# A three-layer interaction tower on one core: picks split inside the first phase, early evacuations moved, x stores moved from SyncE to ScalarE

### Which function is being tuned?

```python
    for i in range(3):                     # LAYER_SIZE = [200, 200, 200]
        z = jnp.einsum('bmd,bnd->bmnd', x, hidden).reshape(B, -1, D)
        cur = jnp.einsum('bcd,co->bod', z, Ws[i]) + bs[i][None, :, None]
        cur = jax.nn.relu(cur)
        if i != 2:
            hidden, direct = (cur[:, :100, :], cur[:, 100:, :])
        else:
            direct = cur
            hidden = cur
        finals.append(direct)
    result = jnp.sum(jnp.concatenate(finals, axis=1), axis=-1)
    ...
    e = jnp.stack([tbl_0[ids[:, 0]], ..., tbl_38[ids[:, 38]]], axis=1)   # (512, 39, 32)
    h = jnp.concatenate([tower(e), dense_ctx], axis=1)
    h = jnp.maximum(h @ W_top1 + b_top1, 0.0)
    h = jnp.maximum(h @ W_top2 + b_top2, 0.0)
    y = h @ W_top3
```

### What does the change do?

The picks of the second block are split: the ones for its three-times tile and its first granule run inside the first granule of (B,-3), the others stay ahead of (B,-2). The evacuations of (B,-3) and (B,-2) move to later places, and SyncE issues two of the four hidden stores of each, ScalarE the other two. SyncE no longer issues stores of x, apart from its part of sub-chunk 0; ScalarE issues them a quarter at a time, at places given by X_QUARTERS. SyncE's list of loads for (A,0) is put in another order.

```diff
--- before.py
+++ after.py
@@ -94,10 +94,10 @@
 
 
 STORE_AT = {"B": 13, "A": 24}
-EARLY_EVAC = {("B", -3): (-2, 0), ("B", -2): (-1, QB), ("B", -1): (0, QB + 2), ("A", 0): (1, QB + 1),
+EARLY_EVAC = {("B", -3): (-2, QB), ("B", -2): (0, QB), ("B", -1): (0, QB + 2), ("A", 0): (1, QB + 1),
               ("C", BLOCKS - 1): (BLOCKS, QB + QA + 2)}
-EARLY_STORE = {("B", -3): (-2, 0), ("B", -2): (-1, QB), ("B", -1): (0, QB + 4), ("A", 0): (1, QB + 3)}
-SHARED_STORE = {("B", -3): 3, ("B", -2): 2}
+EARLY_STORE = {("B", -3): (-2, QB), ("B", -2): (0, QB), ("B", -1): (0, QB + 4), ("A", 0): (1, QB + 3)}
+SHARED_STORE = {("B", -3): 2, ("B", -2): 2}
 EARLY_USER = {("B", 0): ("B", -3), ("A", 0): ("B", -2), ("C", 1): ("B", -1), ("C", BLOCKS): ("A", BLOCKS - 1)}
 EARLY_ACC = {("B", -2): "A", ("B", -1): "C", ("C", BLOCKS): "A"}
 
@@ -163,6 +163,8 @@
     LAST = {"A": QA - 1, "B": QB - 1, "C": QA - 1}
     TURNS = {turn_at(c, n): c * SUBS + n for c in range(CHUNKS) for n in range(SUBS)}
     DOUBLES = {(turn_at(c, 0)[0], turn_at(c, 0)[1] - 2): c for c in range(1, CHUNKS)}
+    X_QUARTERS = {(i, o + 2 + 2 * pb): (n, pb) for (i, o), n in TURNS.items() if n > 1 for pb in range(4)}
+    X_QUARTERS.update({at: (1, pb) for pb, at in enumerate([(-2, QB + 1), (-1, QB + 1), (0, QB + 1), (0, QB + 3)])})
     FETCHES = {fetch_at(c, f): (c, f) for c in range(1, CHUNKS) for f in range(F)}
 
     with ExitStack() as ctx:
@@ -353,12 +355,6 @@
             sp.wait_ge(ones_ready, 2)
             sp.dma_start(pick, pick_in).then_inc(pick_loaded, 16)
 
-            def store_x(n, quarters):
-
-                sp.wait_ge(x_turned, n + 1)
-                for dst, src in x_quarters(n, quarters):
-                    sp.dma_start(dst, src).then_inc(x_stored, 16)
-
             def load_shifted(i):
 
                 if not exists("B", i):
@@ -458,25 +454,20 @@
             load_shifted(-1)
             load_shifted(0)
             store_shared("B", -3)
-            store_x(1, (0,))
+            repeat_x("A", 0)
             load_pair("A", 0, 0)
             load_pair("A", 0, 1)
-            repeat_x("A", 0)
-            store_x(1, (1,))
+            load_pair("A", 0, 2)
             store_shared("B", -2)
-            load_pair("A", 0, 2)
             load_pair("A", 0, 3)
             load_extra("A", 0)
             load_pair("A", 0, 4)
-            store_x(1, (2, 3))
             for i in range(BLOCKS + 1):
                 if i:
                     repeat_x("A", i + 1)
                     load_pair("A", i, 4)
                 for p in range(4):
                     load_pair("C", i, p)
-                    if (i, 4) in TURNS:
-                        store_x(TURNS[i, 4], (p,))
                 load_shifted(i + 1)
                 if i == 0:
                     repeat_x("A", 1)
@@ -485,8 +476,6 @@
                 load_pair("C", i, 4)
                 for p in range(4):
                     load_pair("A", i + 1, p)
-                    if (i, 16) in TURNS:
-                        store_x(TURNS[i, 16], (p,))
                 load_extra("A", i + 1)
                 if i == BLOCKS - AHEAD:
                     sp.wait_ge(x_turned, CHUNKS * SUBS)
@@ -663,6 +652,11 @@
                             store_hidden(kind, j)
                     if (i, o) in DOUBLES:
                         double_fields(DOUBLES[i, o])
+                    if (i, o) in X_QUARTERS:
+                        n, pb = X_QUARTERS[i, o]
+                        act.wait_ge(x_turned, n + 1)
+                        for dst, src in x_quarters(n, (pb,)):
+                            act.dma_start(dst, src).then_inc(x_stored, 16)
                     if o == QB - 1:
                         spread_x("A", i, 0)
                     if o == QB + G - 1:
@@ -884,9 +878,9 @@
                 for t in range(n):
                     pe.matmul(acc["B"][:, 0, 0:2 * UNITS], weights[:, t, 0:P], weights[:, t, :], start=True, stop=True)
 
-            def pick_block(b):
+            def pick_tiles(b, tiles):
                 three = T0 + b
-                for t in (three, *range(T0)):
+                for t in tiles:
                     last = pe.matmul(pick_ps[t][0:PICK, :], pick[:, min(t, T0), :], x_flat[:, b * COLS:(b + 1) * COLS],
                                      start=True, stop=True)
                     if t in (three, TG - 1, 2 * TG - 1, T0 - 1):
@@ -904,7 +898,7 @@
             unused_matmuls(2)
             pe.wait_ge(pick_loaded, 16)
             pe.wait_ge(x_flat_copied, 1)
-            pick_block(0)
+            pick_tiles(0, (T0, *range(T0)))
             unused_matmuls(3)
 
             def granule(kind, i, q):
@@ -927,6 +921,11 @@
                     for u, w, k_high, k_low in tiles:
                         pe.matmul(halves[:, e, 0:2 * UNITS], zh[0:k_high, s, u, e * P:(e + 1) * P],
                                   weights[0:k_high, w, :], start=(q == 0 and u == 0), stop=False)
+                if key == ("B", -3, 0):
+
+                    pe.wait_ge(z_done, Z[key])
+                    pe.wait_ge(x_three_copied, 1)
+                    pick_tiles(1, (T0 + 1, *range(TG)))
                 if key in LOWP:
                     pe.wait_ge(low_pool, LOWP[key])
                 else:
@@ -955,8 +954,7 @@
                     if (kind, i, q) == ("B", -2, 0):
 
                         pe.wait_ge(z_done, Z["B", -3, QB - 1])
-                        pe.wait_ge(x_three_copied, 1)
-                        pick_block(1)
+                        pick_tiles(1, range(TG, T0))
                     if exists(kind, i):
                         granule(kind, i, q)
                     if (i, o) == (BLOCKS, max(DVE_LOW)):
```

### What did one profiled run look like?

The page is one execution under the profiler, slowest core; times in us unless marked ns, Lnnn a source line. Parts: engine busy times, 40 slices in busy tenths (PEclk is TensorE's granted clock), DMA queues, the critical chain, the costliest instruction groups (busy, mean ns, idle before and its releaser), DMA issues.

```text
span 2693.4 us, 50440 instructions
## 1 busy us (share of the span) xinstructions
PE 2636.8 (98%) x17797; PEld 2615.9 (97%) x17797; DVE 1968.0 (73%) x2733; ACT 1533.0 (57%) x2287; POOL 2157.2 (80%) x1378
## 2 busy tenths in 40 slices
PE   2999999999999999999999999999999999999999
PEld 2999999999999999999999999999999999999997
DVE  4677777777777777778777777777777777777774
ACT  4555555555555555555555555555565555555553
POOL 6878988977888888877888888887877877877772
PEclk9999999999999999999999999999999999999999
DMA  4444444445444444445444434434444434434340
GB/s 164 133 130 130 129 112 129 129 119 136 128 113 129 127 113 129 127 113 138 131 115 128 126 114 129 127 111 132 135 114 130 124 112 130 124 112 130 103 122 26
DMA packets 330357, 329.97 MB, mean 123 GB/s; under 512 B 196862, under 2 KB 222388, under 8 KB 329995
## 3 DMA queue, kind: packets, MB, share of 16 engines
q1 hardware_dynamic: 186279, 307.40, 38.1%
q10 hardware_dynamic: 138768, 16.74, 4.0%
q0 software_dynamic: 5056, 2.60, 0.7%
HBM read 305.64 MB, written 20.97 MB: 121 GB/s over the span
## 4 chain that ended last, share of the span: by engine, by line
PE 94%; POOL 4%; issue 2%; DVE 0%; ACT 0%; DMA 0%; POOLq 0%; DVEq 0%; ACTq 0%
PE acc_C L928 26%; PE acc_A L928 26%; PE acc_C L936 15%; PE acc_A L936 15%; PE acc_B L928 6%; PE acc_B L936 3%; POOL z_low L527 2%; POOL x_gathered L508 1%; PE x_spread L949 0%; PE acc_B L983 0%; PE acc_A L949 0%; ACT z_high L583 0%; DMA x_gathered<-tbl,idx 0%; DVE z_full L755 0%; DMA idx<-ids 0%
## 5 line engine op out<-in xcount | busy, mean ns | idle before, releaser
L527 POOL TENSOR_TENSOR z_low<-z_full,z_high 128x768 fp32r<-128x768 f32 (+3 forms) x1216 | 2006.5, 1675 | 472.1 <-ACT z_high L583 458.4
L583 ACT ACTIVATE z_high<-z_full 128x768 fp32r<-128x768 f32 (+3 forms) x1216 | 928.8, 775 | 432.7 <-PE acc_C L936 138.1
L788 DVE TENSOR_TENSOR z_full<-x_spread,hidden_repeated 128x768 f32<-128x768 f32 x896 | 822.8, 948 | 200.7 <-issue 199.6
L928 PE MATMUL acc_A<-weights,z_high 128*128 128x400 f32 (+1 forms) x4044 | 865.2, 347 | 1.5 <-ACT z_high L583 1.5
L928 PE MATMUL acc_C<-weights,z_high 128*128 128x400 f32 (+1 forms) x3920 | 837.6, 347 | 0.1
L928 PEld LDWEIGHTS acc_A<-weights,z_high 128*128 128x128 f32 (+1 forms) x4044 | 692.3, 190 | 2.1 <-ACT z_high L583 2.1
L928 PEld LDWEIGHTS acc_C<-weights,z_high 128*128 128x128 f32 (+1 forms) x3920 | 670.0, 189 | 0.3 <-ACT z_high L583 0.3
L936 PEld LDWEIGHTS acc_A<-weights,z_low 128*128 128x128 f32 (+1 forms) x4044 | 556.0, 191 | 4.9 <-POOL z_low L527 3.4
L936 PE MATMUL acc_A<-weights,z_low 128*128 128x200 f32 (+1 forms) x4044 | 555.9, 271 | 2.1 <-POOL z_low L527 2.1
L936 PEld LDWEIGHTS acc_C<-weights,z_low 128*128 128x128 f32 (+1 forms) x3920 | 539.5, 190 | 1.4 <-POOL z_low L527 1.1
L936 PE MATMUL acc_C<-weights,z_low 128*128 128x200 f32 (+1 forms) x3920 | 537.9, 271 | 0.4 <-POOL z_low L527 0.4
(11 more groups left out here) (95 smaller groups left out, 609.9 us busy)
## 6 DMA issues: line engine op xcount, KB each, us to landing
hidden_repeated<-hidden_dram_B SPq DMA_DIRECT2D x320, 240.0 KB
hidden_repeated<-hidden_dram_A SPq DMA_DIRECT2D x320, 240.0 KB
x_shifted<-x_transposed_dram SPq DMA_DIRECT2D x61, 819.0 KB
x_repeated<-x_transposed_dram SPq DMA_DIRECT2D x128, 360.0 KB
hidden_dram_A<-hidden_transposed ACTq DMA_DIRECT2D x256, 32.0 KB
hidden_dram_B<-hidden_transposed ACTq DMA_DIRECT2D x251, 32.0 KB
x_repeated<-x_transposed_dram SPq DMA_DIRECT2D x128, 60.0 KB
x_three_times<-x_transposed_dram SPq DMA_DIRECT2D x61, 117.0 KB
```

Source lines behind the costliest of these rows:

```text
L527: pool.tensor_tensor(zl[0:k, s, 0:n, :], full_of(*key)[0:k, 0:n, :], zh[0:k, s, 0:n, :].bitcast(f32), ALU.subtract).then_inc(low_pool, 1)
L583: act.activation(zh[0:k, s, 0:n, :], full_of(*key)[0:k, 0:n, :], ACT.Copy).then_inc(zh_done, 1)
L788: dve.tensor_tensor(full_of(*key), xps[:, 0:J, :], hr[:, k % HR_SLOTS, q % 2, :].unsqueeze(1).to_broadcast([P, J, COLS]), ALU.mult).then_i ...
L928: pe.matmul(halves[:, e, 0:2 * UNITS], zh[0:k_high, s, u, e * P:(e + 1) * P], weights[0:k_high, w, :], start=(q == 0 and u == 0), stop=False)
```

### What were the times without the change?

| | us |
|---|---|
| median of 3 runs | 2694.32 (2694.01 to 2694.56) |
| the profiled execution's own time | 2695.27 |
| its span in the profile | 2693.4 |
| TensorE (PE) busy | 2636.8 (98%) |
| GpSimd (POOL) busy | 2157.2 (80%) |
| VectorE (DVE) busy | 1968.0 (73%) |
| ScalarE (ACT) busy | 1533.0 (57%) |
| mean granted TensorE clock | 0.998 of full speed |

### What did the forecast say?

TensorE, busy 98% of the span, was taken as the bound, so only the start could give time back. +1 us at (B,0) and 4.9 us in (A,0) made about 6 us late: 2700.5 us, between 2692 and 2709.

### Faster or slower?

Change in run time: +0.67%.

The changed kernel takes 2711.86 us (2710.51 to 2712.6) against 2694.16 us for the kernel before: a ratio of 1.0067, 95% interval 1.0054 to 1.008. It is slower by 17.7 us, about three times the forecast loss of 6 us.

A forecast was written before the change was run, and what follows sets the result against it.

The forecast's parts named there:

- forecast loss of 6 us: At (B,1): +1 us at (B,0) plus 4.9 us in (A,0), a late start that a full TensorE never makes up.
- The start: Up to (B,1) at 107.16 us: the only stretch that can give time back; (B,1) starts about 6 us late.
- the early picks: Ahead of (B,-2): with the later evacuation of (B,-3) they remove a 1.31 us wait; (B,-2) ends about 5 us earlier.
- the load of x_repeated: Ahead of (B,0): ScalarE waits for it until 80.59 us, so the gain in (B,-2) doesn't reach the end.
- ScalarE's extra issues: First granules of (A,0): two x quarters (3.6 us) and two hidden stores (1.3 us), 4.9 us, nearly all a TensorE wait.
- The sum: Start up to (B,1): +1 us at (B,0) plus 4.9 us in (A,0), about 6 us late.
- The regrouping by itself: At the start: about 5 us won in (B,-2) doesn't reach the end, as (B,0) waits for ScalarE and x_repeated.
- The step that failed: After the start: later x quarters add 1.8 us each to ScalarE, several slots ahead; nothing to a few us lost.
- SyncE's relief: SyncE issuing fewer stores: buys nothing, as TensorE doesn't wait for its loads there.

### Why the direction was right and the size was wrong

The main cause: ScalarE takes up nothing that stands behind a DMA in its list until that DMA is issued, and the change gives it 240 x stores of about 0.5 us each. With all of them back on SyncE and the rest of the change kept (the split picks, the later evacuations, the new order of loads: the regrouping), the kernel took 2696.82 us where the kernel before took 2692.92 and the changed one 2711.86; the timeline of TensorE puts 17.17 - 1.95 = 15.2 of the 17.2 us of the loss on these stores.

**The start came out near its size, in part by luck.** The forecast was that the early picks end (B,-2), the second phase, about 5 us sooner, that this gain stops at the load of x_repeated, that (B,0) starts 1 us late, and that ScalarE's extra issues cost another 4.9 us in (A,0), nearly all as a wait of TensorE: 6 us at (B,1). (B,-2) ended about 4 us sooner; TensorE then waited 4.88 us for (B,-1), because ScalarE had issued two hidden stores and an x quarter ahead of it. (B,0) started 1.54 us late and (B,1) 6.14 us late, so 4.60 us were lost between them, but not as forecast. (A,0) took 24.01 us instead of 18.16, 5.85 us more. Some 1.9 of them are the clock: two of its granules took 5.41 instead of 3.51 us, as the granted clock was 0.50 of full speed from 96.1 to 99.5 us. TensorE's waits with a row of their own come to 2.65 us there. (B,0) up to the start of (A,0) took 1.25 us less, because the stretch at clock 0.50 that it had before (81.2 to 88.0 us) was gone; a phase B at full clock takes 4.10 us. The sum had no term for the clock, and these two effects of it work against each other, so that 4.60 came close to 4.9 is in part chance.

**The regrouping by itself buys nothing**, as forecast. It moved (B,-2) up by 2.2 us, but ScalarE then waited 4.75 us for x_repeated and got it at 80.42 us, where it had it at 80.59 before. Its small loss, a ratio of 1.0013 with an interval of 1.0003 to 1.0022, wasn't split further.

**The step that failed** was "later x quarters add 1.8 us each to ScalarE, which there runs several slots ahead; I expect nothing to a few us from them". They cost 11.5 us: with the stores from sub-chunk 2 on back on SyncE, TensorE ended 5.63 instead of 17.17 us late. Some 1.7 us of that are the stores of sub-chunks 2 and 3, in blocks 1 and 2; 9.9 us came in three jumps at the end of blocks 13, 29 and 45 and just behind. The 1.8 us were about right (2.06 us in block 13 at place 24, the last of the 25 granule places of a block). Wrong was to hold one quarter against the lead, without what ScalarE issues next to it and without adding up the quarters of two blocks.

In blocks 12 and 13 ScalarE issues 16 quarters, and hardly gets back what lead it loses there. The last quarter of a block's second sub-chunk stands right behind the four hidden stores, so one stop lasts about 5.05 instead of 2.56 us. In block 12 that cost ScalarE 2.5 us of its lead and TensorE nothing. The quarters at other places took another 2.5 us of lead, as four stores (some 2 us, once 3.14 with a slow one among them) don't fit into the waits of about 1 us that it mostly has there, and the second stop of 5 us, in block 13, took 2.5 us more. GpSimd lives on ScalarE's output, ran dry for 3.20 us instead of 0.71 and had a lag of 7.5 us: so much later than in the kernel before did it start its next low parts, less the lateness that TensorE already had.

GpSimd can't make that good at once, since here it has no slack: seven low parts in a row took 12.64 us, 1.81 us each, where TensorE takes 1.76 us for a granule. TensorE could bear a lag of 2.9, 2.5 and 3.9 us at the three places, about one and a half to two granules and not several slots, and lost what went beyond: 4.6, 3.5 and 1.7 us. The same three cushions, to 0.1 us, come out of four kernels with different lags. At the first of them TensorE waits for ScalarE first (1.42 us) and then for GpSimd (0.19, 0.26 and 0.92 us). ScalarE is busy 56% of the span, and that share hides it: what counted was the lag left by its stops against the cushion of the engine behind it.

Four runs bear this out. With as many stores on ScalarE, but those of the later chunks two or three at a place and none at place 24, the later loss fell from 9.9 to 0.0 us (2702.55 us); there GpSimd lagged by 2.6 us at most. With the last quarter moved from place 24, but two others nearly side by side, 4.8 us were left (2706.56 us); GpSimd ran dry for 4.40 us at those two and lagged by up to 6.2 us. With only the second sub-chunk of each block on ScalarE, whose last quarter meets the hidden stores, 7.3 us were left (2710.99 us). With the later stores on SyncE it was 0.0 us (2701.77 us). So ScalarE's total issue time isn't the cause of the later loss; the bunching of issues into long stops, and the lag that it leaves in GpSimd, is.

**SyncE's relief**, forecast to buy nothing, bought nothing: in the kernel before TensorE waits directly for no load past the gathers at the start, and the one load that held up ScalarE, x_repeated, came no earlier with the change (82.13 against 80.59 us). The Trainium skill, "DMA: Bandwidth & Descriptors", section "Issuing engines are not separate DMA queues", says that issuing from several engines saves only the issuing engine's own time, which it calls usually small beside the transfer. No run here tests the first half. The second half is no comfort here, as stores of about 0.5 us each, at the wrong places of ScalarE's list, cost TensorE 15.2 us.

**What stays open.** The third cushion is larger than the others by 1.0 to 1.4 us. GpSimd issues gathers (0.96 us each) behind the first two places and none behind the third, which fits, and so does block 12, where no gather follows and a lag of 3.1 us cost nothing; but no run tested it. Whether quarters of four would do no harm with place 24 cleared and wider gaps between them, or lots of two would do harm at place 24, wasn't tried. Nor was it tried how the start divides among its parts: regrouping alone loses 1.95 us there, the stores alone 3.70, both together 7.32.

### What carries over to other kernels?

Moving DMA issues to an engine that is little busy is free only while the lag that its stops leave in the next engine stays below that engine's cushion. Look up what is already issued at each place and add it, and add the lag of earlier stops where nothing makes it good: the first stop of 5 us cost TensorE nothing here, the second did. Here issues in twos and threes went mostly into waits that ScalarE had anyway, and lots of four didn't. Read busy shares by stretch and not over the span, as a lost lead costs most where the next engine has no slack.

### What was not expected of the hardware?

An x store took 0.3 to 0.6 us of ScalarE's time as a rule, but single ones were far slower: at 611.48 us of the changed kernel four took 3.14 us, 1.71 us of it one of them. What slowed it wasn't looked into.

```profile
611.48 3.14 ACTq L659 DMA_DIRECT2D x_transposed_dram<-x_transposed  x4
614.72 0.85 ACT L572 ACTIVATE z_high<-z_full 128x768 fp32r<-128x768 f32 x1 [2.40 <-PE acc_A L935]
```

ScalarE's next instruction starts 0.1 us after the last issue ends. That agrees with the Trainium skill, "Perfetto Trace Analysis", section "DMA Instruction — HWDGE (DVE, Sync)", where the issuing sequencer is free for its next instruction only at the end of the time that the profiler reports for the DMA. So each issue row on a compute engine is to be read as time in which that engine gets no new work; it isn't in the busy share.
